# Node stages as own programs, statistics counted one stage ahead, constants moved beside the first edge stage

## What was changed

`prepare` keeps six loads (indices, `W`, `a`), one transpose and two products; the zeros are queued by ScalarE after those loads, the zeros tile is set by VectorE. The other loads go to SyncE beside the first eight groups of `edges0`, the folding of constants to the ends of TensorE's and VectorE's programs there. `nodes1`: the bias enters through a GpSimd addition, the map tile has four banks, `project` and `finish` come at lag 8. `edges2` loads two groups of `x2` per turn and counts `bn_stats` of all nodes; one wide `roots_of_stats` follows. `nodes2` (own program, eight slots) uses those factors, counts the statistics of the rows that it produces, and `edges3` begins with a second `roots_of_stats`. `nodes3` (own program, eight slots) computes no statistics.

```diff
-        prepare(nc, a, g)
-        edges0(nc, g)
+            q = prepare(nc, a, g, late)
+            edges0(nc, g, q)
-        nodes(nc, g, 2, None)
+        nodes2(nc, g)
-        nodes(nc, g, 3, out)
+        nodes3(nc, g, out)
 # prepare
-                sp.wait_ge(cleared, 4)
-                for to, of in graph_loads: ...
-                sp.wait_ge(loaded, 16 * len(loads))
-                sp.wait_ge(zeros_set, 1)
-                zero_first(sp, g)
-                sp.wait_ge(tiles_copied, 1)
...
+                sp.wait_ge(cleared, 2)
+                    for to, of in first_loads: ...
+                sp.wait_ge(edges_cleared, 2)
+                for to, of in q.graph_loads: ...
...
+                act.wait_ge(zeros_set, 1)
+                act.wait_ge(first_loaded, 16 * len(first_loads))
+                zero_first(act, g)
 # edges0
-                pipeline(sp, EDGE_GROUPS, [(0, save), (4, zero_along(sp, s, g, 1))])
+                pipeline(sp, EDGE_GROUPS, [(0, save), (0, load_rest(sp, nc, q)), (4, zero_along(sp, s, g, 1))])
+                store_tiles(sp, g, q)
+                rest_of_constants(dve, g, q, p_rest[:, 0, :], p_rest[:, 1, :])
+                rest_of_products(pe, g, q, p_rest[:, 0, :], p_rest[:, 1, :])
 # edges2
+                def load_nodes(i, b):
+                    grp = RING * i + b
+                    if beyond(i, b, RING):
+                        sp.wait_ge(nodes_counted, RING * (i - 1) + b + 1)
+                    for k in range(2):
+                        sp.dma_start(nodes_in[:, b, k * J:(k + 1) * J, :],
+                                     g.X[2][bass.ds((grp * 2 + k) * GROUP, GROUP), :]...).then_inc(nodes_loaded[b], 16)
+                pipeline(sp, EDGE_GROUPS, [(0, load), (2, load_nodes), (4, zero_along(sp, s, g, 3))])
+                def nodes_moment(i, b):
+                    dve.wait_ge(nodes_loaded[b], 32 * (i + 1))
+                    for k in range(2 * J):
+                        ins = dve.bn_stats(g.stats[:, ...], nodes_in[:, b, k, :])
+                    ins.then_inc(nodes_counted, 1)
+                    (3, known_rows(dve, s, g)), (3, compare), (3, add_weight), (4, message), (4, nodes_moment)])
+                dve.wait_ge(nodes_counted, EDGE_GROUPS)
+                roots_of_stats(dve, all_steps, g.stats, g.rstd, g.shift, all_w)
 # edges3, ahead of VectorE's pipeline
+                roots_of_stats(dve, all_steps, g.stats, g.rstd, g.shift, all_w)
 # nodes1
+                def add_bias(i, b):
+                    pool.tensor_tensor(base[:, b, :, :], x1[:, b, :, :], g.c2[:, :, :], ALU.add).then_inc(base_ready, 1)
-                pipeline(dve, NODE_GROUPS, [(1 - QUAD, inverse_ahead), (6, mix), (0, inverse_last), (0, scale_sums),
-                                            (1, add_exp), (0, add_pos), (1, moment), (1, roots), (7, finish)],
+                pipeline(dve, NODE_GROUPS, [(1 - QUAD, inverse_ahead), (0, inverse_last), (0, scale_sums), (6, mix),
+                                            (0, add_pos), (1, add_exp), (1, moment), (8, finish), (1, roots)],
-                    pe.wait_ge(mid_ready, 2 * grp)
+                    if later(i, b, 2):
+                        pe.wait_ge(mid_ready, 2 * (grp - 1))
-                    pe.matmul(p_out[:, b % 2, :], ones[:, :], g.c2[0:1, :, :]..., start=True, stop=False)
-                pipeline(pe, NODE_GROUPS, [(6, turn), (7, project), (6, first_map)], NR, loops)
+                pipeline(pe, NODE_GROUPS, [(6, turn), (8, project), (6, first_map)], NR, loops)
 # nodes2 and nodes3 in place of nodes: the programs of the engines
+                pipeline(dve, NODE_GROUPS, [(5, finish), (1, add_bias), (5, next_moment), (2, add_sums)], NR, loops)
+                pipeline(pe, NODE_GROUPS, [(2, first_map), (1, turn), (4, project), (3, turn_hidden)], NR, loops)
+                pipeline(act, NODE_GROUPS, [(4, hidden), (0, norm), (1, copy)], NR, loops)
+                pipeline(pool, NODE_GROUPS, [(0, add_bias)], NR, NODE_GROUPS // NR - 1)
+                pipeline(dve, NODE_GROUPS, [(2, add_sums), (1, inverse), (4, finish)], NR, NODE_GROUPS // NR - 1)
+                pipeline(pe, NODE_GROUPS, [(1, turn), (3, turn_hidden), (4, project), (1, first_map)], NR,
+                         NODE_GROUPS // NR - 1)
+                pipeline(act, NODE_GROUPS, [(4, hidden), (1, copy), (0, norm)], NR, NODE_GROUPS // NR - 1)
+def roots_of_stats(dve, sem, stats, r, t, work):
+    diff, both, var, tmp = (w[:, :] for w in work)   # [128, 392] each
+    link.done(dve.tensor_tensor(diff, stats[:, :, 1], stats[:, :, 4], ALU.subtract))
...
+    for _ in rsqrt_in_steps(dve, 0, link, var, r[:, :], tmp):
+        pass
+    dve.scalar_tensor_tensor(out=t[:, :], in0=both, scalar=-0.5, in1=r[:, :], op0=ALU.mult, op1=ALU.mult)
```

More of the change, by code:

```diff
@@ new lines, in prepare @@
+def prepare(nc, a, g, late):
+    q = Parts()
+    sb, sem, _ = makers(nc, late, "late")
+    raw = [sb("raw_src", [P, ET], I32), sb("raw_dst", [P, ET], I32)]
+    part = sb("part", [P, J], I32)
+    q.one_row = sb("one_row", [1, 17])
+    ones = sb("ones", [P, P])
+    W = sb("W", [P, P])
+    a12 = sb("a12", [P, 2])
+    a1s = sb("a1s", [P, P])
+    q.We1 = sb("We1", [16, 2 * D])
+    q.We1T = sb("We1T", [P, 2, 17])
+    q.We2 = sb("We2", [P, 2, D])
+    q.be1 = sb("be1", [P, 2])
+    q.be2 = sb("be2", [1, D])
+    q.bn1 = sb("bn1", [P, 5, 2])
+    q.bn2 = sb("bn2", [P, 5, D])
+    q.var = sb("var", [P, 2 + D])
+    q.scale = sb("scale", [P, 2 + D])
+    q.tmp = sb("root_tmp", [P, 2 + D])
+    q.c2 = sb("c2row", [P, D])
+    q.enc = sb("enc", [P, D])
+    q.encT = sb("encT", [P, D])
+    q.encb = sb("encb", [P, 1])
+    q.encbs = sb("encbs", [P, P])
+    q.sigw = sb("sigw", [P, 16])
+    q.sigb = sb("sigb", [P, 16])
+    q.msgw = sb("msgw", [P, D])
+    q.msgb = sb("msgb", [P, 1])
+    q.aggt = sb("aggt", [P, D])
+    q.aggb = sb("aggb", [P, 1])
+    q.ones = ones
+    q.loaded, q.graph, q.turned, q.copied, q.product, q.vec, q.tiles_turned, q.tiles_copied = (
+        sem(n) for n in ("weights_loaded", "graph_loaded", "turned", "turned_copied", "products_ready", "vec_step",
+                         "tiles_turned", "tiles_copied"))
+    q.loads = [
+        (q.We1[:, :], a["L1_gnn_We1"]), (q.We2[:, :, :], a["L1_gnn_We2"].rearrange("(c k) n -> k c n", k=P)),
+        (q.be1[:, :], columns(a["L1_gnn_be1"])), (q.be2[:, :], a["L1_gnn_be2"].rearrange("(o n) -> o n", o=1)),
+        (g.eps1[:, :], spread(a["L1_gnn_eps"])), (g.Wm1[:, :], a["L1_gnn_Wm1"]),
+        (g.Wm2[:, :, :], a["L1_gnn_Wm2"].rearrange("(c k) n -> k c n", k=P)),
+        (g.eW1s[:, :], a["L2_gnn_eW1"][0:P, :]), (g.eW1d[:, :], a["L2_gnn_eW1"][P:2 * P, :]),
+        (g.eW1w[:, :], columns(a["L2_gnn_eW1"][2 * P:2 * P + 1, :].rearrange("o n -> (o n)"))),
+        (g.eb1[:, :], columns(a["L2_gnn_eb1"])), (g.eb2[:, :], columns(a["L2_gnn_eb2"])),
+        (g.eW2[:, :, :], a["L2_gnn_eW2"].rearrange("(c k) n -> k c n", k=P)),
+        (g.nW1a[:, :], a["L2_gnn_nW1"][0:P, :]),
+        (g.nW1b[:, :, :], a["L2_gnn_nW1"][P:3 * P, :].rearrange("(c k) n -> k c n", k=P)),
+        (g.nb1[:, :], columns(a["L2_gnn_nb1"])),
+        (g.nW2[:, :, :], a["L2_gnn_nW2"].rearrange("(c k) n -> k c n", k=P)),
+        (q.enc[:, :], a["L3_gnn_enc_w"]), (q.encb[:, :], column(a["L3_gnn_enc_b"])),
+        (q.sigw[:, :], a["L3_gnn_sig_w"]), (q.sigb[:, :], spread(a["L3_gnn_sig_b"])),
+        (q.msgw[:, :], a["L3_gnn_msg_w"]), (q.msgb[:, :], column(a["L3_gnn_msg_b"])),
+        (q.aggt[:, :], a["L3_gnn_agg_w"][0:P, :]), (g.Wbot[:, :], a["L3_gnn_agg_w"][P:2 * P, :]),
+        (q.aggb[:, :], column(a["L3_gnn_agg_b"])), (g.dec[:, :], a["L3_gnn_dec_w"]),
+    ]
+    q.loads += [(q.bn1[:, k, :], columns(a["L1_gnn_" + n])) for k, n in enumerate(("g1", "b1", "m1", "v1", "bm1"))]
+    q.loads += [(q.bn2[:, k, :], spread(a["L1_gnn_" + n])) for k, n in enumerate(("g2", "b2", "m2", "v2", "bm2"))]
+    for j in range(J):
+        q.loads += [(g.nb2[:, j, :], spread(a["L2_gnn_nb2"])), (g.decb[:, j, :], spread(a["L3_gnn_dec_b"]))]
+    first_loads = []
+    for to, of in ((raw[0], a["src"]), (raw[1], a["dst"])):
+        first_loads += [(to[0:FULL_P, :], of[0:FULL_P * ET].rearrange("(p t) -> p t", t=ET)),
+                        (to[FULL_P:FULL_P + 1, 0:REST], of[FULL_P * ET:E].rearrange("(p t) -> p t", p=1))]
+    first_loads += [(W[:, :], a["L0_gnn_W"]), (a12[:, :], columns(a["L0_gnn_a"].rearrange("n o -> (n o)")))]
+    ew, ef = a["edge_weight1"].rearrange("e o -> (e o)"), a["edge_attr_16"]
+    q.graph_loads = [
+        (g.ew[0:FULL_P, :], ew[0:FULL_P * ET].rearrange("(p t) -> p t", t=ET)),
+        (g.ew[FULL_P:FULL_P + 1, 0:REST], ew[FULL_P * ET:E].rearrange("(p t) -> p t", p=1)),
+        (g.ef[0:FULL_P, :], ef[0:FULL_P * ET, :].rearrange("(p t) d -> p (t d)", t=ET)),
+        (g.ef[FULL_P:FULL_P + 1, 0:REST * 16], ef[FULL_P * ET:E, :].rearrange("(p t) d -> p (t d)", p=1))]
+    with ExitStack() as ctx:
+        _, sem, ps = makers(nc, ctx, "prepare")
```

(168 more changed lines are left out.)

621 lines of the change are left out of this document (256 added, 365 removed).

## What the kernel has to compute

```python
h = relu(layernorm(x)); x = x + L0(h)   # z = h@W.T; alpha = clip(exp(-leaky(z[src]@a1 + z[dst]@a2)))
                                        # elu(segsum(alpha * z[dst], src) / segsum(alpha, src))
h = relu(layernorm(x)); x = x + L1(h)   # msg = relu(edge_mlp(edge_attr) + h[src]); u = (1+eps)*h + segsum(msg, dst)
                                        # bn(relu(bn(u@Wm1)) @ Wm2)
h = relu(layernorm(x)); x = x + L2(h)   # m = silu(silu([h[src], h[dst], w]@eW1 + eb1) @ eW2 + eb2)
                                        # silu([h, segsum(m, src)] @ nW1 + nb1) @ nW2 + nb2
h = relu(layernorm(x)); x = x + L3(h)   # q = h@enc + b; weights: softmax over src of cosine(q[src]@sig, q[dst]@sig)
                                        # relu([q, segsum(weight * relu(q@msg)[dst], src)] @ agg + b) @ dec + b
```

## Baseline

| | |
|---|---|
| median of 3 runs | 5034.13 us (5028.09 to 5050.26) |
| the profiled execution | 5049.98 us, span 5048.3 us |
| busy: TensorE (PE), VectorE (DVE), GpSimd (POOL), ScalarE (ACT) | 68%, 62%, 61%, 44% |
| mean granted TensorE clock | 0.808 of full |

### Its profile

How to read it: one execution, slowest core, us unless ns; L and a number is a source line. 1 busy time by engine, 2 the same in 40 slices (tenths; PEclk the granted TensorE clock), 3 DMA queues, 4 the chain that set the end, 5 groups by cost and what they waited for, 6 DMA issues and landing times. The chain is left out here.

```text
span 5048.3 us, 79585 instructions
## 1 busy us (share of the span) xinstructions
PE 3445.5 (68%) x17768; PEld 2715.5 (54%) x17768; DVE 3143.9 (62%) x14454; ACT 2231.7 (44%) x4711; POOL 3056.9 (61%) x2770
## 2 busy tenths in 40 slices
PE   0334443356666598897999999799976665665777
PEld 0333333345555355554666666599965554554666
DVE  0666666567776577874544444488865555555998
ACT  0232222234333466664444444366643333333666
POOL 0677777778887100004777777444457777775555
PEclk9866666656555789998999999899986666667999
DMA  6344444446666545543666666566633333333555
GB/s 230 87 91 93 90 90 92 89 113 148 147 144 146 185 152 167 175 141 80 119 119 120 120 119 122 129 208 208 210 120 45 45 45 46 45 45 84 187 188 172
DMA packets 420142, 625.75 MB, mean 124 GB/s; under 512 B 67184, under 2 KB 221702, under 8 KB 418671
## 3 DMA queue, kind: packets, MB, share of 16 engines
q1 hardware_dynamic: 254588, 466.57, 27.2%
q0 software_dynamic: 156800, 154.58, 21.8%
q10 hardware_dynamic: 8562, 2.74, 0.3%
HBM read 339.02 MB, written 284.62 MB: 124 GB/s over the span
## 5 line engine op out<-in xcount | busy, mean ns | idle before, releaser
L616 POOL DMA_INDIRECT sums<-edges_total,edges_scatter_to x784 | 1239.2, 1581 | 290.4 <-issue 230.4
L601 POOL DMA_INDIRECT edges_rows<-x,edges_index x784 | 754.7, 963 | 920.7 <-DVE edges_index L630 683.0
L146 DVE BATCH_NORM_STATS2 edges_stats<-edges_rows 128x6 f32<-128x128 f32 x1176 | 267.0, 281 | 873.2 <-DMA edges_rows<-x,edges_index 642.7
L778 PE MATMUL edges_p_tail<-edges_msg,edges_equal 128*128 128x256 f32 (+1 forms) x1960 | 447.8, 403 | 292.1 <-DVE edges_equal L760 223.9
L778 PEld LDWEIGHTS edges_p_tail<-edges_msg,edges_equal 128*128 128x128 f32 x1960 | 392.4, 257 | 397.2 <-DVE edges_equal L760 283.5
L196 ACT ACTIVATE edges_rows<-edges_rows,edges_shift,edges_rstd 128x128 f32<-128x128 f32 x1176 | 468.1, 480 | 232.8 <-DVE edges_shift L182 201.5
L601 POOL DMA_INDIRECT edges_rows<-in_x,edges_index x392 | 375.2, 957 | 249.2 <-DVE edges_index L630 130.3
L778 PE MATMUL edges_p_tot<-edges_msg,edges_equal 128*128 128x129 f32 (+1 forms) x1960 | 416.6, 404 | 9.9 <-DVE edges_equal L760 6.3
L2155 ACT ACTIVATE nodes_h<-nodes_slots,nodes_shift,nodes_rstd 128x128 f32<-128x128 f32 x784 | 323.0, 482 | 222.6 <-DVE nodes_shift L2030 222.6
L778 PEld LDWEIGHTS edges_p_tot<-edges_msg,edges_equal 128*128 128x128 f32 x1960 | 403.5, 316 | 21.1 <-issue 17.3
L904 PE MATMUL edges_p_turned<-ident,edges_rows 128*128 128x128 f32 x196 | 54.1, 431 | 457.2 <-ACT edges_rows L196 457.2
(11 more groups left out here) (257 smaller groups left out, 8759.7 us busy)
## 6 DMA issues: line engine op xcount, KB each, us to landing
sums<-zeros SPq DMA_DIRECT2D x192, 264.0 KB
x<-nodes_done SPq DMA_DIRECT2D x196, 256.0 KB, 2.6
nodes_slots<-x SPq DMA_DIRECT2D x196, 256.0 KB, 2.7
nodes_slots<-sums SPq DMA_DIRECT2D x98, 512.0 KB, 3.6
sums<-zeros SPq DMA_DIRECT2D x9, 2838.0 KB, 28.8
sums<-zeros SPq DMA_DIRECT2D x192, 133.0 KB
sums<-zeros SPq DMA_DIRECT2D x192, 132.0 KB
nodes_t<-sums SPq DMA_DIRECT2D x98, 258.0 KB, 2.8
```

The costliest lines, as they stand in the source:

```text
L146: ins = dve.bn_stats(stats[:, k, :], x)
L601: pool.indirect_dma_start(rows[:, b, j, :], None, of[:, :], bass.IndirectOffsetOnAxis(ap=index[:, b, j:j + 1], axis=0)).then_inc(s.gathere ...
L616: pool.indirect_dma_start(table[:, :], bass.IndirectOffsetOnAxis(ap=s.to[:, b, j:j + 1], axis=0), s.total[:, b, j, :], None, compute_op=AL ...
L778: ins = pe.matmul(to(j), pairs(s.equal[:, b % 2, :], k)[:, j * P:(j + 1) * P], messages(k), start=(k == j), stop=(k == J - 1))
```

## Expected

The prediction took the kernel as stages separated by barriers, each with its own bound, so savings add: -55 + 5 - 70 - 80 + 20 = -180, about 4855 us, between 4775 and 4935.

## On the chip

The kernel now needs 3.8% less time.

The changed kernel takes 4849.87 us (median of 4 runs, 4846.91 to 4851.0) against 5041.1 us of the kernel before; the ratio is 0.9622, 95% interval 0.9596 to 0.9647. The forecast was 4855 us. The sum came close; four of its terms did not. GpSimd's timeline gives the stage borders in both traces: the first gather and the end of the last scatter of each edge stage.

| stretch (us) | before | after | change | forecast |
|---|---|---|---|---|
| start to the first gather of `edges1` | 1024.6 | 1003.7 | -20.9 | -50 |
| `edges1`, to its last scatter | 637.1 | 639.3 | +2.2 | 0 |
| first node stage, to the first gather of `edges2` | 662.2 | 624.7 | -37.5 | -70 |
| `edges2`, to its last scatter | 887.8 | 889.0 | +1.2 | +10 |
| second node stage with the wide roots, to the first gather of `edges3` | 524.5 | 511.7 | -12.8 | +10 |

The account below looks back on a forecast made before the run.

Parts of the forecast that it names:

- The third node stage, forecast -80: Third node stage: counting, aggregating and the shift leave VectorE (94% busy), saving 0.8 us x 98 groups, -80 us.
- TensorE binds at about 3.4 us: Third node stage: with VectorE relieved, TensorE becomes the bound at about 3.4 us a group, from 4.2 us.
- The second node stage, forecast 0: Second node stage: TensorE is 100% busy and keeps all of its work, so 0 us is saved.
- +10 for the wide roots: Ahead of the third edge stage's first index: the wide roots on 392 columns add 10 us.
- lighter VectorE work buys nothing: Second node stage: relieving VectorE saves 0 us, as TensorE is 100% busy and keeps all its work.
- The start, forecast -55 to the first scatter: Start: with fewer loads and products ahead, the first scatter comes near 135 us instead of 191.34, -55 us.
- +5 for constants at the end of the first edge stage: End of the first edge stage: computing the constants there costs about 5 us.
- the zeros then run beside the first gathers, the remaining loads and constants beside the first edge stage: Start: this work moves beside gathers and a stage bound by GpSimd; part of the -55 us to the first scatter.
- The first node stage, forecast -70: First node stage: the bias matmuls leave TensorE, a doubled map tile removes a wait, VectorE becomes the bound; -70 us.
- about 0.7 us x 98 groups: First node stage: saving per group, off 5.9 us, times the number of groups, giving -70 us.
- The second edge stage, forecast +10: Second edge stage: eight counts and 512 KB more a group are mostly hidden behind saturated GpSimd, costing 10 us.
- strongest other side: Second edge stage: TensorE, 91% busy, stalls 4 us in each of 49 groups; 196 us return, about 5050 us.

## Afterwards

### Why the total was right and four of its terms were not

**The main cause** of the measured gain of 191 us is the third node stage: 438.6 us became 307.4, 131 us less, because VectorE no longer makes the statistics there and the engines' programs have a new order. With the statistics made ahead but the engines' programs in their former order the stage took 347.5 us, 91 us less than before; the other 40 us are the new order, as in the former one TensorE waited 0.37 us a group for ScalarE. With the statistics put back in the former order VectorE was 92% busy and the stage took 455.6 us: the statistics cost 108 us there, and the stage's own program without their removal gains nothing. With four slots of rows instead of eight it took 309.0 us, which is no difference that the runs can tell.

**The third node stage, forecast -80, measured -131.** The mechanism was right (VectorE was the bound and lets go). The step that failed is "TensorE binds at about 3.4 us". Its 77% of 4.2 us before are 3.2 us of busy time, and the forecast took no less than that; the same 24 matmuls then ran in 2.9 us a group, at 99% busy. In the kernel before TensorE waited 0.9 us a group for ScalarE, and its rows were longer (1.16 us for the eight matmuls of the last product, 1.06 without the gap). Before and after, the first matmuls behind that gap:

```profile
4805.15 0.66 PE L2085 MATMUL nodes_p_turned<-ident,nodes_h 128*128 128x128 f32 x4 [0.90 <-ACT nodes_h L2155]
4805.80 1.15 PE L2127 MATMUL nodes_p_out<-dec,nodes_mid 128*128 128x128 f32 x8
```

```profile
4702.98 1.06 PE L2271 MATMUL nodes_p_out<-dec,nodes_mid 128*128 128x128 f32 x8
```

The Trainium skill, Perfetto Trace Analysis, section Identifying the Most-Contended Engine, states that matmul busy time is no good measure of how close one is to the limit, because pipelined instructions look smaller in the trace. The trace agrees that the share misleads, here through rows longer than the work needs: 77% busy hid a third of a microsecond a group.

**The second node stage, forecast 0 with +10 for the wide roots, measured -13.** The roots cost 11 us (3656.5 to 3667.3 us on VectorE, ahead of the first index), as forecast. The stage itself became 24 us shorter. The failed step is of the same kind: TensorE is 100% busy, so "lighter VectorE work buys nothing". At 100% busy in both kernels TensorE did 723 matmuls per 100 us before and 750 after, 0.18 us less a group, 17 us over 98 groups. The other 7 us lie at the stage's start: its first group was finished 29 us after the last scatter, for 36 us before. Which part of the new program does either wasn't tried.

**The start, forecast -55 to the first scatter and +5 for constants at the end of the first edge stage, measured -21.** The failed step is "the zeros then run beside the first gathers, the remaining loads and constants beside the first edge stage", as if they cost the stage nothing. The load of the edge features is still issued in the preparation, behind the six loads that it waits for. It covers 127 partitions, and its packets of 12.5 KB moved one behind the other, from 20 to 143 us; the first save of gathered rows stood behind it on SyncE's queue and landed at 145 us. ScalarE waited for that save, and all others for ScalarE. Splitting only this load in 112 and 15 partitions took 66 us off: 4783.55 us, with the first scatter at 103 us, where the forecast had 135. In the kernel before the same packets took 60 us (40 to 100 us), 0.47 us each, and VectorE waited for them until 100.6 us, but inside the preparation, with nothing of the first stage behind them. The zeros, on a queue of their own after the change, doubled that: while packets of the zeros (0.85 us each) still moved, until 119 us, those of the load mostly stood 1.3 to 1.5 us apart, and 0.47 us from then on. No run moved the zeros alone. The +5 for the constants was too much: VectorE had them at 985 us, before the last scatter at 992.

The Trainium skill, DMA: Bandwidth & Descriptors, section Why a DMA increments its semaphore by 16 and not by 1, states that such a DMA runs on the largest number of engines up to 16 that divides its outer size, so 128 partitions use 16 and 127 use one. The run with the split agrees (66 us), and so does the DMA share of 0.09, one and a half of 16 engines, from 120 to 140 us, while that load and small ones were all that moved.

**The first node stage, forecast -70, measured -38.** That the product of a row of ones with the bias leaves TensorE was right (89% busy became 77%). The failed step is "about 0.7 us x 98 groups", taken off 5.9 us a group. The 5.9 us were read from the stage's fastest stretch, and that one stayed at 17 groups in 100 us. From its first finished group to its last the stage went from 6.31 to 5.86 us a group, 0.45 us, and the gain lies where it had been slower. Before and after (busy us and instructions of TensorE, its weight loads, VectorE, ScalarE and GpSimd; granted clock, DMA share, GB/s; at 26 and 24 matmuls a group, 37 and 42 groups):

```profile
1700.00:1950.00 250.00, 226.45 (x965) 137.69 (x963) 177.04 (x525) 154.65 (x299) 0.00 (x0) 0.88 0.49 157
```

```profile
1700.00:1950.00 250.00, 192.25 (x1019) 137.48 (x1018) 204.09 (x591) 175.68 (x337) 53.38 (x42) 0.93 0.55 177
```

VectorE didn't become a full engine, it stayed at 82%, and not for GpSimd's sake. Without GpSimd's addition the kernel took 4850.37 us, the same. VectorE waits for TensorE's product, 0.5 us in three groups of four and 2 us in the fourth, where 3.6 us of small root instructions had let TensorE idle for 3.9 us; the granted clock of the stretch is 0.93, and behind that idle time it is 0.57 over four us, so a part ran at the lower of the two levels, and the 16 matmuls after the gap took 3.16 us for 1.95. So TensorE idles for VectorE, and VectorE then waits for a TensorE that runs at the lower clock after idling. This is read from the trace; no run took the chain of roots out.

**The second edge stage, forecast +10, measured +1.** GpSimd's issue of gathers and scatters (some 68 in 100 us at 12 a group, near 18 us a group in both kernels) hides VectorE's rise from 45% to 54% and 512 KB more a group. The stall of 4 us a group that the forecast named as its strongest other side didn't appear.

So the forecast came within about 5 us of the median by luck: -51, -23 and -9 on one side (third node stage, second node stage, second edge stage) stood against +29 and +32 on the other (start and first node stage).

### What to carry to other kernels

A busy share of TensorE is not a floor: what its instructions take back to back is read from a stretch without gaps, not from an average with gaps; and the pace of a whole stage is read from all of its stretches, not from the fastest. Before work is moved beside a stage, look at the queue that it joins: whatever the stage itself needs there comes behind a slow load, as the save did here for 66 us. When statistics are put into or taken out of a pipelined loop, the order of every engine's program has to be read again: the same statistics cost 109 us in one order and 378 us in another.

### What the runs showed of the hardware

- A load of 127 rows of 12.5 KB was followed on its queue by a save whose issue took 49 us; with the rows as 112 and 15 it took 0.37 us. The 127 packets moved one behind the other, until 143 us; as 112 and 15 rows they had all moved by 35 us. In both runs the zeros kept the DMA engines full meanwhile (410 and 422 GB/s from 40 to 60 us).
- A VectorE instruction on four elements per partition took 0.97 us instead of 0.17 while GpSimd's addition of 512 elements was under way: with the statistics put back in the third node stage it took 0.7 to 1 us in 94 of 98 groups, each time ending within 0.03 us of the addition, and 0.16 to 0.17 us in the four groups where none ran or the addition started behind it. The Trainium skill, SBUF — State Buffer, section Who interferes with whom, describes this as an exclusive lock on a pair of ports that VectorE and GpSimd share, held for a whole instruction. The case agrees for a one-input `tensor_scalar` and for the two-input shift (1.08 us on average in the two node stages before the change, where an addition ran beside each; 0.16 us in the run with the statistics put back, where none did in most groups).
- A wait that ends with GpSimd's instruction need not be its cost: in the first node stage VectorE's last addition stood 0.48 us and started as GpSimd's addition ended, and with that addition gone its wait of 0.49 us stayed and ended with TensorE.
